# Two-layer sequence kernel: the decay broadcasts of the chunked scan written two head groups ahead, and the next chunk's loads released by other counts

## The chip, the cores and the metric

One Trainium2 chip with eight cores, in two dies of four. Each core runs the same program on its own batch element of 2048 tokens by 2048 features; nothing passes between cores. The metric is the device time in microseconds of the slowest core.

## The reference, cut to what matters

Two layers, each of an attention-like block and a feed-forward block with residuals and layer norms in front. The change touches only the block of layer 0, a Mamba-2 style state space layer. After an input projection, a short convolution and a softplus it does, in chunks of tokens, this (64 heads, 64 features per head, state size 128):

```python
dA_cum = jnp.cumsum(dt * A)                      # per head
L = exp(dA_cum[c] - dA_cum[s]) for s <= c, else 0
Y_diag = einsum('cn,sn,hcs,shp->chp', C, B, L, x * dt)
states = einsum('cn,ch,chp->hpn', B, exp(dA_cum[-1] - dA_cum), x * dt)
hprev  = hprev * exp(dA_cum[-1]) + states        # from chunk to chunk
Y_off  = einsum('cn,hpn,ch->chp', C, hprev, exp(dA_cum))
y = Y_diag + Y_off + x * D
yn = rmsnorm(y * silu(z)) ; out = yn @ out_proj_w.T
```

## The kernel before, in words

It is written by hand, engine by engine. Each engine has its own list of instructions, run in the order written, and engines wait for one another by counting semaphores: `sp` counts TensorE (PE), `sv` VectorE (DVE), `ss` ScalarE (ACT), `sq` GpSimd (POOL), and `sha[0]`, `sha[1]`, `sd`, `sg` count DMAs. Each stage takes a stretch of numbers with `reserve(n)`, so `p_g + 1` means "the first PE signal of this stage has come".

The scan stage walks over 8 chunks of 256 tokens. A chunk has four parts.

1. Loads (L786 to L803). SyncE (SP) loads the chunk's `x` (2 MB) and `z` (2 MB) into `Hbuf` and a small `dt` tile into `dtc`, which lies in `wslab`. Before, these wait until every earlier instruction of DVE, PE, ACT and POOL is done.
2. Head of the chunk (L806 to L935). DVE waits for `dtc`, makes the cumulative sum, and GpSimd writes it to DRAM and reads it back as single rows (L923, L928) into `dnslab`. DVE makes `x*dt` (L840) and `x*D` (L860), two 128x4096 operations each.
3. Sixteen head groups of four heads, g = 0 to 15 (L956 to L1085). For each:
   - PE broadcasts the rows of the cumulative sum over 128 partitions, two f32 matmuls of one row by 512 columns (L972). They go to PSUM through `pbc(g, pr)`: banks 0 and 1 for even g, bank 5 and `ptb[0]` for odd g, so there are two places in turn.
   - ACT takes for each of two halves four `Abs` with a bias (L1012) and one `Exp` (L1019), giving `d8`, which also has two places in turn (`d8p[g % 2]`).
   - DVE multiplies both halves by the masked `C*B` product into `M4` (L1030), then makes `bds4` (L1039).
   - PE takes `M4` times `x*dt` (L980, 16 matmuls), `C` times the state (L986, 2 matmuls), then `bds4` times `x*dt` (L995, 8 matmuls).
   - DVE reads those from PSUM and adds up y (L1054, L1062, L1069, twice) and the new state (L1073, L1082).
4. Tail (L1098 to L1188). GpSimd multiplies by `silu(z)` (L1104), ACT and DVE normalise, PE transposes (L1157), and the output projection runs 16 slabs of 32 matmuls (L1168) out of `dnslab`, each slab a 1 MB load by SP (L1181). DVE adds the results to the residual (L1188).

In the group loop PE's order is L972, L980, L986, L995, then the next group. L972 of group g waits for ACT's work on group g-2, for the place in PSUM. ACT waits for `p_g + 1`, the broadcast of its own group, and from g = 2 on for DVE's reading of `d8` of group g-2. All groups lie in one block with no barrier between them; every engine branches once per group.

Of the kernel before, what the change touches and what calls it, by code (L numbers as in the profile page):

```python
# [35 lines left out]
def build(blocks=ALL_BLOCKS):  # L36
# [48 lines left out]
    with ctx:  # L85
# [75 lines left out]
        sha = [SC(ctx, nc, f"sha{i}") for i in range(2)]  # L161
        sgb = [SC(ctx, nc, f"sgb{i}") for i in range(2)]
        sp = SC(ctx, nc, "sp")
        sv = SC(ctx, nc, "sv")
# [214 lines left out]
        if "l0a" in blocks:  # L379
# [377 lines left out]
            def st_row(h):  # L757
                g = h // 16
                if g < 3:
                    return stage0[32 * g:32 * g + 1, :], ones_f128[32 * g:32 * g + 1, :]  # L760
                return stage1[0:1, :], ones_f128[0:1, :]
# [7 lines left out]
                    return False  # L769
            MBLK = nc.Block()  # L770
            MBLK.__enter__()
            for cc in range(NCH):
                t0c = cc * CH
                PRV = sv.n
# [10 lines left out]
                with _SameBlk(MBLK) as blk:  # L785
                    @blk.sync  # L786
                    def _(s):
                        s.wait_ge(sv.h, PRV)
                        s.wait_ge(sp.h, PRP)
                        s.wait_ge(ss.h, PRS)  # L790
                        s.wait_ge(sq.h, PRQ)
                        s.dma_start(out=Hbuf[:, 0:8192]
                                    .rearrange("p (ct m) -> p ct m", m=4096),
                                    in_=xtm_d[t0c:t0c + CH, :]
                                    .rearrange("(ct p) m -> p ct m", p=P)
                                    ).then_inc(sha[0].h, 16)
                        s.dma_start(out=Hbuf[:, 8192:16384]
                                    .rearrange("p (ct m) -> p ct m", m=4096),
                                    in_=ztm_d[t0c:t0c + CH, :]
                                    .rearrange("(ct p) m -> p ct m", p=P)  # L800
                                    ).then_inc(sha[1].h, 16)
                        s.wait_ge(sd.h, d_c2)
                        s.dma_start(out=dtc[:, :],  # L803
                                    in_=dt_d[:, t0c:t0c + CH]).then_inc(sd.h, 16)
# [140 lines left out]
                def pbc(g_, pr):  # L945
                    if g_ % 2 == 0:
                        return pbank(pr)[:, 0:512]
                    return pbank(5)[:, 0:512] if pr == 0 else ptb0f
# [3 lines left out]
                t2s = tpool[1][:, 0:256]  # L952
                htmp = tpool[1][:, 256:512]
                NG = 16
                for g in range(NG):
                    H0 = g * 4  # L956
                    d8 = d8p[g % 2]
                    p_g = sp.reserve(4)
                    s_g = ss.reserve(10)
                    v_g = sv.reserve(12)  # L960
                    with _SameBlk(MBLK) as blk:
                        @blk.tensor
                        def _(t):
                            if g == 0:
                                t.wait_ge(ss.h, s_g)
                                t.wait_ge(sv.h, v_g)
                            elif g >= 2:
                                t.wait_ge(ss.h, s_g - 10)
                            for pr in range(2):
                                h = H0 + pr * 2  # L970
                                row, ones1 = st_row(h)
                                ins = t.matmul(pbc(g, pr), ones1,  # L972
                                               row[:, (h % 16) * 256:(h % 16) * 256 + 512],
                                               start=True, stop=True)
                            ins.then_inc(sp.h, 1)
                            t.wait_ge(sv.h, v_g + 2)
                            for hh in range(4):
                                for ch in range(2):
                                    for sh in range(2):
                                        ins = t.matmul(  # L980
                                            pbank(2)[:, (ch * 4 + hh) * 64:(ch * 4 + hh + 1) * 64],
                                            M4[sh][:, hh * 256 + ch * 128:hh * 256 + (ch + 1) * 128],
                                            Xdt[sh][:, (H0 + hh) * 64:(H0 + hh + 1) * 64],
                                            start=(sh == 0), stop=(sh == 1))
                            for ch in range(2):
                                ins = t.matmul(  # L986
                                    pbank(3)[:, ch * 256:(ch + 1) * 256],
                                    C_fm[:, t0c + ch * 128:t0c + (ch + 1) * 128],
                                    Hbf[:, H0 * 64:(H0 + 4) * 64],
                                    start=True, stop=True)  # L990
                            ins.then_inc(sp.h, 1)
                            t.wait_ge(sv.h, v_g + 4)
                            for hh in range(4):
                                for sh in range(2):
                                    ins = t.matmul(  # L995
                                        pbank(4)[:, hh * 64:(hh + 1) * 64],
                                        bds4[sh][:, hh * 128:(hh + 1) * 128],
                                        Xdt[sh][:, (H0 + hh) * 64:(H0 + hh + 1) * 64],
                                        start=(sh == 0), stop=(sh == 1))
                                if hh == 1:  # L1000
                                    ins.then_inc(sp.h, 1)
                            ins.then_inc(sp.h, 1)

                        @blk.scalar
                        def _(sc):
                            sc.wait_ge(sp.h, p_g + 1)
                            if g >= 2:
                                sc.wait_ge(sv.h, v_g - 22)
                            for sh in range(2):
# [14 lines left out]
                        def _(v):  # L1024
                            v.wait_ge(sq.h, q_c2 + 2)
                            if g >= 1:
                                v.wait_ge(sp.h, p_g - 2)
                            for sh in range(2):
                                v.wait_ge(ss.h, s_g + 5 * sh + 5)
                                v.tensor_tensor(  # L1030
# [3 lines left out]
                                        .rearrange("p (o m) -> p o m", o=1)  # L1034
                                        .broadcast_to([P, 4, 256]),
                                    op=ALU.mult).then_inc(sv.h, 1)
                            v.wait_ge(sp.h, p_g)
                            for sh in range(2):
                                v.tensor_tensor(  # L1039
                                    out=bds4[sh].rearrange("p (h m) -> p h m", m=128),  # L1040
# [4 lines left out]
                                        .rearrange("p (h o) -> p h o", o=1)  # L1045
                                        .broadcast_to([P, 4, 128]),
                                    op=ALU.mult).then_inc(sv.h, 1)
                            v.wait_ge(sp.h, p_g + 2)
                            if g >= 1:
                                v.wait_ge(sv.h, v_g - 2)  # L1050
                            for ch in range(2):
# [13 lines left out]
                                                op=ALU.add).then_inc(sv.h, 1)  # L1065
                                v.wait_ge(sv.h, v_g + 6 + 3 * ch)
                                if ch == 0:
                                    v.wait_ge(sp.h, p_g + 4)
                                v.tensor_tensor(out=y2[ch][:, H0 * 64:(H0 + 4) * 64],  # L1069
                                                in0=t1s, in1=t2s,  # L1070
                                                op=ALU.add).then_inc(sv.h, 1)
# [15 lines left out]
                P6_S = ss.n  # L1087
                P6_V = sv.n
                P6_Q = sq.n
                p_6 = sp.reserve(8)  # L1090
                s_6 = ss.reserve(6)
                v_6 = sv.reserve(10)
# [1050 lines left out]
```

## Time and profile before

| what | value |
|---|---|
| median of the runs | 13828.98 us (13821.46 to 13836.5, 2 runs) |
| profiled execution, its own time | 14022.49 us |
| its span (slowest core, core 3) | 14020.9 us |
| mean granted TensorE clock, core 3 | 0.701 of full |
| mean granted clock of die 0 / die 1 | 0.702 / 0.718 |
| busy: PE, DVE, ACT, POOL | 42%, 20%, 15%, 7% |
| first chunk's loads issued | at 3227.42 us |
| second chunk's loads issued | at 3592.55 us |
| eighth chunk's loads issued | at 5834.01 us |

The times are microseconds from the span's start. The profiled execution is one run, longer than the median of the timed runs. A row of the timeline gives start, duration, engine, source line, operation, the tiles written and read, a count, and in brackets the idle time before it with what ended it. `PEclk` is the share of the full TensorE clock that was granted.

### The profile page before, as it was taken

The numbers are of one execution on the slowest core, as the hardware profiler recorded it, in microseconds if no ns is written. First come the engines' busy times: TensorE is split into PE (matmuls) and PEld (weight loads), VectorE is DVE, ScalarE is ACT, GpSimd is POOL, SyncE is SP. The second block draws the span as 40 slices with busy tenths as digits, with TensorE's granted clock in tenths as the row PEclk, the third lists the DMA queues.
The fourth block names the chain that finished last, engine by engine and source line by source line (L and its number), as shares of the span: only waits on it lengthen the run. The fifth ranks groups of instructions, "written<-read, shape, count | busy, mean of one in ns | idle before, by whom it ended". The sixth has DMA issues, their size and how long they took to land. (4 is left out here: it accounts for less than half of the span.)

```text
span 14020.9 us, 82319 instructions; the slowest of 8 cores (13748.1 to 14020.9 us)
## 1 busy us (share of the span) xinstructions
PE 5827.1 (42%) x28710; PEld 2791.8 (20%) x28710; DVE 2804.2 (20%) x6263; ACT 2057.2 (15%) x3290; POOL 1020.2 (7%) x949
## 2 busy tenths in 40 slices
PE   0000585553444444435501524624000005988977
PEld 0000242221222222222200212211000002333433
DVE  1000202333333333322221443442000000000001
ACT  0000111113233222221100021011202101011010
POOL 1001200000000000021112001000000010000000
PEclk9999798775666655656655656656555558889898
DMA  7784121110111111120033100102678543333333
GB/s 169 170 181 93 30 60 37 36 33 14 61 61 61 61 61 61 61 72 0 0 62 62 33 0 24 36 0 55 139 152 185 135 101 106 110 126 117 131 110 142
DMA packets 669940, 1104.17 MB, mean 79 GB/s; under 512 B 489835, under 2 KB 495101, under 8 KB 630559
## 3 DMA queue, kind: packets, MB, share of 16 engines
q1 hardware_dynamic: 582384, 751.52, 17.2%
q0 software_dynamic: 87152, 347.38, 12.9%
q8 instruction: 239, 3.92, 0.1%
q14 instruction: 165, 1.35, 0.0%
HBM read 826.96 MB, written 309.59 MB: 81 GB/s over the span
## 5 line engine op out<-in xcount | busy, mean ns | idle before, releaser
L277 PE MATMUL pf<-res,ones_col 128*1 128x512 bf16 (+1 forms) x288 | 88.3, 482 | 2764.1 <-PEq L1941 1910.2
L2001 PE MATMUL pf<-xqt,wslab 128*128 128x512 bf16 x4096 | 979.6, 400 | 192.3 <-DMA wslab<-blk_up 157.1
L581 PE MATMUL pf<-Hbuf,wslab 128*128 128x512 bf16 x4224 | 986.5, 397 | 41.1 <-DMA wslab<-blk_ip 27.7
L2037 PE MATMUL pf<-Hbuf,dnslab 128*128 128x512 bf16 x4096 | 953.1, 399 | 36.0 <-DMA dnslab<-blk_dn 36.0
L277 PEld LDWEIGHTS pf<-res,ones_col 128*1 128x1 bf16 x288 | 27.9, 105 | 2826.8 <-issue 2817.7
L1168 PE MATMUL pf<-xqt,dnslab 128*128 128x256 bf16 x4096 | 522.4, 293 | 157.2 <-DMA dnslab<-blk_op 148.0
L2001 PEld LDWEIGHTS pf<-xqt,wslab 128*128 128x128 bf16 x4096 | 404.6, 101 | 768.7 <-issue 482.9
L581 PEld LDWEIGHTS pf<-Hbuf,wslab 128*128 128x128 bf16 x4224 | 428.8, 102 | 572.7 <-issue 125.7
L980 PE MATMUL pf<-Hbuf,xqt 128*128 128x64 bf16 x2048 | 129.4, 239 | 985.1 <-DVE xqt L1030 985.1
L2037 PEld LDWEIGHTS pf<-Hbuf,dnslab 128*128 128x128 bf16 x4096 | 416.5, 102 | 572.7 <-issue 245.7
L329 POOL TENSOR_TENSOR tpool<-res,lnA 128x512 bf16<-128x512 bf16 (+1 forms) x288 | 303.4, 1072 | 3022.7 <-DVE lnB L315 2972.0
L295 DVE TENSOR_SCALAR m2rows<-pf 1x512 f32<-1x512 f32 (+1 forms) x18 | 11.3, 627 | 2353.8 <-PE pf L277 2353.8
L1168 PEld LDWEIGHTS pf<-xqt,dnslab 128*128 128x128 bf16 x4096 | 423.2, 105 | 255.3 <-issue 180.8
L2048 DVE SCALAR_TENSOR_TENSOR res<-pf,dsosf,res 128x512 bf16<-128x512 f32 x64 | 48.1, 751 | 2022.2 <-PE pf L2037 2022.2
L442 PE MATMUL pf<-identf,dnslab 32*128 32x32 f32 x1 | 0.3, 283 | 959.7 <-DMA dnslab<-L_attn_norm_weight 959.7
L972 PE MATMUL pf<-dnslab,ones_f 1*128 1x512 f32 x384 | 374.0, 1109 | 54.5 <-DVE Hbuf L860 54.5
L262 ACT ACT_TABLE_LOAD x18 | 23.1, 1283 | 2514.9 <-PEq L2020 757.6
L1030 DVE TENSOR_TENSOR xqt<-xqt,wslab 128x1024 bf16<-128x1024 bf16 x256 | 177.3, 692 | 892.1 <-ACT xqt L1019 881.7
L980 PEld LDWEIGHTS pf<-Hbuf,xqt 128*128 128x128 bf16 x2048 | 112.5, 127 | 1182.8 <-issue 1182.8
L1265 PE MATMUL pf<-Hbuf,xqt 128*128 128x512 bf16 x1024 | 273.5, 438 | 114.7 <-PEq L254 96.8
L363 ACT ACTIVATE dnslab<-dnslab 128x2048 bf16<-128x2048 bf16 (+1 forms) x80 | 234.5, 2933 | 540.3 <-DMA dnslab<-L_ffn_up_weight 348.2
L591 PE MATMUL ptb<-ident,dnslab 128*128 128x128 bf16 x1024 | 94.2, 266 | 514.9 <-ACT dnslab L621 434.5
(277 smaller groups left out, 7840.5 us busy)
## 6 DMA issues: line engine op xcount, KB each, us to landing
dnslab<-blk_op SPq DMA_DIRECT2D x128, 1024.0 KB, 5.2
wslab<-blk_up SPq DMA_DIRECT2D x256, 512.0 KB, 3.9
dnslab<-blk_dn SPq DMA_DIRECT2D x64, 2048.0 KB, 7.7
dnslab<-L_attn_in_proj_w POOLq DMA_DIRECT2D x66, 512.0 KB, 6.9
pc_ip<-dnslab SPq DMA_DIRECT2D x66, 512.0 KB, 3.5
blk_ip<-Hbuf POOLq DMA_DIRECT2D x16, 2112.0 KB, 15.6
wslab<-blk_ip SPq DMA_DIRECT2D x66, 512.0 KB, 3.7
dnslab<-L_ffn_up_weight POOLq DMA_DIRECT2D x64, 512.0 KB, 6.9
```

The source lines that it names most:

```text
L277: ins = t.matmul(pbank(4)[0:1, 0:W], ones_col[:, :], res[f][:, tok0:tok0 + W], start=(f == 0), stop=(f == DF - 1))
L329: g.tensor_tensor(out=tpool[f % 2][:, 0:W], in0=res[f][:, tok0:tok0 + W], in1=lnA[:, 0:W], op=ALU.mult).then_inc(sq.h, 1)
L363: sc.sign(out=dnslab[i % 2][0:rows, 0:width], in_=dnslab[i % 2][0:rows, 0:width]).then_inc(ss.h, 1)
L581: ins = t.matmul(pbank(b)[:, 0:512], wslab[fs % 2][:, k * P:(k + 1) * P], xafull[k][:, b * 512:(b + 1) * 512], start=(k == 0), stop=(k == ...
L591: ins = t.transpose(ptb[bt][:, j * 128:(j + 1) * 128], sil_out[:, (bt * 8 + j) * 128:(bt * 8 + j + 1) * 128], ident[:, :])
L972: ins = t.matmul(pbc(g, pr), ones1, row[:, (h % 16) * 256:(h % 16) * 256 + 512], start=True, stop=True)
L980: ins = t.matmul(pbank(2)[:, (ch * 4 + hh) * 64:(ch * 4 + hh + 1) * 64], M4[sh][:, hh * 256 + ch * 128:hh * 256 + (ch + 1) * 128], Xdt[sh] ...
L1030: v.tensor_tensor(out=M4[sh].rearrange("p (h m) -> p h m", m=256), in0=d8[sh].rearrange("p (h m) -> p h m", m=256), in1=gt_sb[:, sh * 256: ...
L1168: ins = t.matmul(pbank(2 + dmc % 2)[:, 0:256], opsl[dmc % 2][:, di * 128:(di + 1) * 128], ynfm[di][:, 0:256], start=(di == 0), stop=(di == ...
L1265: ins = t.matmul(pbank(b)[:, 0:512], xq[nk][:, c0:c0 + 128], wsl[nk][:, b * 512:(b + 1) * 512], start=(nk == 0), stop=(nk == DF - 1))
L2001: ins = t.matmul(pbank(hc % 2)[:, 0:512], wslab[hc % 2][:, k * P:(k + 1) * P], xq[k][:, 0:512], start=(k == 0), stop=(k == DF - 1))
L2037: ins = t.matmul(pbank(2 + dmc % 2)[:, 0:512], dnslab[dmc % 2][:, hc * P:(hc + 1) * P], Hbuf[:, hc * 512:(hc + 1) * 512], start=(hc == 0), ...
```

## The change

Two things. In the group loop the broadcast is taken out of its own group: group 0 issues the broadcasts of groups 0, 1 and 2, and group g issues that of g+2, ahead of its own L980 matmuls, after a wait for ACT's last `Abs` of group g (`s_g + 9`). The counts of the `sp` semaphore that others wait for are kept in the dictionaries `BC`, `YD` and `SD`. And SP's loads of a chunk no longer wait for all earlier work of DVE and PE, but for the end of the previous chunk's group loop, with two added waits for the projection's slab loads.

```diff
@@ chunk loop
+            PREV_GV = None
+            PREV_GP = None
                     @blk.sync
                     def _(s):
-                        s.wait_ge(sv.h, PRV)
-                        s.wait_ge(sp.h, PRP)
+                        s.wait_ge(sv.h, PRV if PREV_GV is None else PREV_GV)
+                        s.wait_ge(sp.h, PRP if PREV_GP is None else PREV_GP)
                         s.wait_ge(ss.h, PRS)
                         s.wait_ge(sq.h, PRQ)
+                        s.wait_ge(sha[0].h, hx[0])
+                        s.wait_ge(sha[1].h, hx[1])
@@ group loop
+                def emit_bcast(t, j):
+                    for pr in range(2):
+                        h = j * 4 + pr * 2
+                        row, ones1 = st_row(h)
+                        ins = t.matmul(pbc(j, pr), ones1,
+                                       row[:, (h % 16) * 256:(h % 16) * 256 + 512],
+                                       start=True, stop=True)
+                    ins.then_inc(sp.h, 1)
+
                 for g in range(NG):
-                    p_g = sp.reserve(4)
+                    npg = 4 + (2 if g == 0 else 0) - (1 if g >= NG - 2 else 0)
+                    p_g = sp.reserve(npg)
...
                         @blk.tensor
                         def _(t):
                             if g == 0:
                                 t.wait_ge(ss.h, s_g)
                                 t.wait_ge(sv.h, v_g)
-                            elif g >= 2:
-                                t.wait_ge(ss.h, s_g - 10)
-                            for pr in range(2):
...
-                            ins.then_inc(sp.h, 1)
+                                emit_bcast(t, 0)
+                                emit_bcast(t, 1)
+                                t.wait_ge(ss.h, s_g + 9)
+                                emit_bcast(t, 2)
+                            elif g + 2 < NG:
+                                t.wait_ge(ss.h, s_g + 9)
+                                emit_bcast(t, g + 2)
                             t.wait_ge(sv.h, v_g + 2)
...
                         @blk.scalar
-                            sc.wait_ge(sp.h, p_g + 1)
+                            sc.wait_ge(sp.h, BC[g])
...
                         @blk.vector
-                                v.wait_ge(sp.h, p_g - 2)
+                                v.wait_ge(sp.h, YD[g - 1])
...
-                            v.wait_ge(sp.h, p_g)
+                            if g >= 1:
+                                v.wait_ge(sp.h, SD[g - 1])
...
-                            v.wait_ge(sp.h, p_g + 2)
+                            v.wait_ge(sp.h, YD[g])
...
-                                    v.wait_ge(sp.h, p_g + 4)
+                                    v.wait_ge(sp.h, SD[g])
```

On PE, at the start of a chunk's group loop, this stands before: the broadcast of group 0 (the two `128x512` rows that read `dnslab`), its own matmuls, then the broadcast of group 1 and its matmuls.

```order
L972 MATMUL pf<-dnslab,ones_f 128x512 [waits ss,sv]
L972 MATMUL pf<-dnslab,ones_f 128x512
L980 MATMUL pf<-Hbuf,xqt 128x64 [waits sv]
L980 MATMUL pf<-Hbuf,xqt 128x64 x15
L986 MATMUL pf<-Hbuf,bcfm 128x256 x2
L995 MATMUL pf<-Hbuf,sqs 128x64 [waits sv]
L995 MATMUL pf<-Hbuf,sqs 128x64 x7
L962 UNCONDITIONAL_BRANCH
L972 MATMUL pf<-dnslab,ones_f 128x512
L972 MATMUL ptb<-dnslab,ones_f 128x512
L980 MATMUL pf<-Hbuf,xqt 128x64 [waits sv]
```

And now, on PE at the same place (the lines are those of the changed kernel: L967 is the broadcast, L1007, L1013 and L1022 were L980, L986 and L995):

```order
L967 MATMUL pf<-dnslab,ones_f 128x512 [waits ss,sv]
L967 MATMUL pf<-dnslab,ones_f 128x512 x2
L967 MATMUL ptb<-dnslab,ones_f 128x512
L967 MATMUL pf<-dnslab,ones_f 128x512 [waits ss]
L967 MATMUL pf<-dnslab,ones_f 128x512
L1007 MATMUL pf<-Hbuf,xqt 128x64 [waits sv]
L1007 MATMUL pf<-Hbuf,xqt 128x64 x15
L1013 MATMUL pf<-Hbuf,bcfm 128x256 x2
L1022 MATMUL pf<-Hbuf,sqs 128x64 [waits sv]
L1022 MATMUL pf<-Hbuf,sqs 128x64 x7
L991 UNCONDITIONAL_BRANCH
L967 MATMUL pf<-dnslab,ones_f 128x512 [waits ss]
```

Three broadcasts stand ahead of group 0's own matmuls, the third behind a wait for ACT. From then on each group begins with the broadcast of the group two further on, so the broadcast that ACT needs next never stands behind matmuls of the group before it. The number of matmuls is the same.

On SP, at the end of one chunk and the start of the next, this stands before:

```order
L1181 DMA dnslab<-blk_op 128x4096 [waits sp] x16
L786 UNCONDITIONAL_BRANCH
L792 DMA Hbuf<-xtm_d 128x2x4096 [waits sv,sp,ss,sq]
L797 DMA Hbuf<-ztm_d 128x2x4096
L803 DMA wslab<-dt_d 64x256 [waits sd]
```

And now:

```order
L1211 DMA dnslab<-blk_op 128x4096 [waits sp] x16
L788 UNCONDITIONAL_BRANCH
L796 DMA Hbuf<-xtm_d 128x2x4096 [waits sv,sp,ss,sq,sha0,sha1]
L801 DMA Hbuf<-ztm_d 128x2x4096
L807 DMA wslab<-dt_d 64x256 [waits sd]
```

Nothing moved on SP's queue: the loads still stand behind all sixteen slab loads. Only what the first of them waits for is another: lower counts of `sv` and `sp`, and the landing of the slabs.

## Rows read from the trace of the kernel before

**Rows 1.** Windows of core 3: first chunk's groups, its output projection, the last stage.
```profile
core 3: us, PE busy (x) PEld busy (x) DVE busy (x) ACT busy (x) POOL busy (x), PEclk, DMA share, GB/s
3267.00:3483.00 216.00, 89.18 (x480) 42.79 (x480) 87.26 (x193) 102.78 (x176) 0.05 (x1) 0.50 0.00 0
3517.00:3592.00 75.00, 60.61 (x512) 50.37 (x512) 6.49 (x16) 0.00 (x0) 0.00 (x0) 0.96 0.59 207
12000.00:14020.00 2020.00, 1735.25 (x7419) 739.15 (x7416) 139.37 (x394) 172.35 (x252) 63.80 (x64) 0.87 0.36 122
```

**Rows 2.** Groups by line in the first chunk's group loop (busy, mean ns, idle).
```profile
L1030 DVE TENSOR_TENSOR xqt<-xqt,wslab 128x1024 bf16<-128x1024 bf16 x32 | 22.2, 693 | 111.4 <-ACT xqt L1019 111.4
...
L1012 ACT ACT_TABLE_LOAD x16 | 20.5, 1283 | 110.3 <-PE pf L972 56.9 <-PE ptb L972 53.4
L980 PE MATMUL pf<-Hbuf,xqt 128*128 128x64 bf16 x256 | 16.2, 239 | 123.3 <-DVE xqt L1030 123.3
```

**Rows 3.** Timeline of one head group, the second of the first chunk.
```profile
3280.10 0.43 DVE L1054 TENSOR_TENSOR tpool<-pf,lnB 128x256 bf16<-128x256 f32 x1 [0.49 <-PE pf L986]
...
3280.35 2.07 PE L972 MATMUL pf<-dnslab,ones_f 1*128 1x512 f32 x2
...
3282.22 1.91 PE L972 MATMUL ptb<-dnslab,ones_f 1*128 1x512 f32 x2
...
3283.02 0.42 DVE L1082 TENSOR_TENSOR Hbuf<-tpool,pf 128x256 bf16<-128x256 bf16 x1
3284.21 1.28 ACT L1012 ACT_TABLE_LOAD   x1 [6.59 <-PE ptb L972]
...
3289.77 1.06 ACT L1019 ACTIVATE xqt<-xqt 128x1024 bf16<-128x1024 bf16 x1
3290.93 0.69 DVE L1030 TENSOR_TENSOR xqt<-xqt,wslab 128x1024 bf16<-128x1024 bf16 x1 [1.91 <-ACT xqt L1019]
3291.54 1.28 DVE L1039 TENSOR_TENSOR sqs<-lnA,lnB 128x512 bf16<-128x512 bf16 x2
...
3291.77 1.01 PE L980 MATMUL pf<-Hbuf,xqt 128*128 128x64 bf16 x16 [7.64 <-DVE xqt L1030]
...
3293.00 0.63 PE L995 MATMUL pf<-Hbuf,sqs 128*128 128x64 bf16 x8
3293.39 0.42 DVE L1054 TENSOR_TENSOR tpool<-pf,lnB 128x256 bf16<-128x256 f32 x1 [0.56 <-PE pf L986]
...
3297.48 1.28 ACT L1012 ACT_TABLE_LOAD   x1 [6.65 <-PE pf L972]
```

**Rows 4.** Timeline, first and last work of the first chunk's group loop.
```profile
3267.18 3.75 PE L972 MATMUL pf<-dnslab,ones_f 1*128 1x512 f32 x4 [6.81 <-DVE Hbuf L860]
...
3271.00 1.28 ACT L1012 ACT_TABLE_LOAD   x1 [10.31 <-PE pf L972]
...
3482.32 0.42 DVE L1082 TENSOR_TENSOR Hbuf<-tpool,pf 128x256 bf16<-128x256 bf16 x1
```

**Rows 5.** Timeline of SP's queue at the first and the last of seven chunk boundaries.
```profile
3512.27 70.86 SPq L1181 DMA_DIRECT2D dnslab<-blk_op  x16
3592.55 0.37 SPq L792 DMA_DIRECT2D Hbuf<-xtm_d  x1
...
5750.65 72.30 SPq L1181 DMA_DIRECT2D dnslab<-blk_op  x16
5834.01 0.37 SPq L792 DMA_DIRECT2D Hbuf<-xtm_d  x1
```

**Rows 6.** Source line L1181, time from issue to landing of its 128 loads.
```profile
DMA to landing us min/median/max: 4.8/5.2/9.4
```

**Rows 7.** Timeline of DVE at the first chunk boundary.
```profile
3606.82 0.34 DVE L811 TENSOR_SCALAR m2rows<-wslab,fstat 64x256 f32<-64x256 f32 x1 [14.51 <-DMA wslab<-dt_d]
```

**Rows 8.** Timeline, a table load close behind other ACT work (layer 0's feed-forward).
```profile
6386.20 0.20 ACT L1293 ACTIVATE fstat<-fstat 128x1 f32<-128x1 f32 x1
...
6386.74 1.28 ACT L1296 ACT_TABLE_LOAD   x1 [0.34 <-DVE fstat L1310]
```

More of the change, by code:

```diff
@@ L954, in build @@
                 NG = 16
+                BC = {}
+                YD = {}
+                SD = {}
+                def emit_bcast(t, j):
[6 more added lines that the diff above has]
+                    ins.then_inc(sp.h, 1)
                 for g in range(NG):
@@ L957, in build @@
                     d8 = d8p[g % 2]
-                    p_g = sp.reserve(4)
+                    npg = 4 + (2 if g == 0 else 0) - (1 if g >= NG - 2 else 0)
+                    p_g = sp.reserve(npg)
                     s_g = ss.reserve(10)
                     v_g = sv.reserve(12)
+                    pv = p_g
+                    if g == 0:
+                        BC[0] = pv + 1
+                        BC[1] = pv + 2
+                        BC[2] = pv + 3
+                        pv += 3
+                    elif g + 2 < NG:
+                        BC[g + 2] = pv + 1
+                        pv += 1
+                    YD[g] = pv + 1
+                    SD[g] = pv + 3
                     with _SameBlk(MBLK) as blk:
@@ L966, in _ @@
                                 t.wait_ge(sv.h, v_g)
-                            elif g >= 2:
-                                t.wait_ge(ss.h, s_g - 10)
-                            for pr in range(2):
[L970 to L974, printed above, removed]
-                            ins.then_inc(sp.h, 1)
+                                emit_bcast(t, 0)
+                                emit_bcast(t, 1)
+                                t.wait_ge(ss.h, s_g + 9)
+                                emit_bcast(t, 2)
+                            elif g + 2 < NG:
+                                t.wait_ge(ss.h, s_g + 9)
+                                emit_bcast(t, g + 2)
                             t.wait_ge(sv.h, v_g + 2)
@@ L1089, in build @@
                 P6_Q = sq.n
+                PREV_GP = P6_P
+                PREV_GV = P6_V
                 p_6 = sp.reserve(8)
```

## The prediction

> **What bounds the kernel now.** I began with the windows of the stages. In the group loop of one chunk, 216 us long, no engine is busy half the time: PE 89 us, DVE 87, ACT 103, and the DMAs do nothing [rows 1]. So engines wait for one another in a ring there. The groups by line name it: PE's L980 matmuls stood idle 123 us for DVE's L1030, that operation 111 us for ACT, and ACT's table loads 110 us for PE's broadcast L972 [rows 2]. Three engines take turns, and each works once a turn.
>
> The timeline of one group gives the turn [rows 3]. PE starts the broadcast at 3280.35 and ends it at 3284.13 (3282.22 + 1.91): 3.78 us. ACT starts at 3284.21 and ends its last `Exp` at 3290.83: 6.62 us. DVE's second L1030 ends at 3291.62, PE's L980 starts at 3291.77, and its L995 ends at 3293.63, by when the next broadcast has begun. ACT's next table load is at 3297.48, a turn of 13.27 us. The parts: 3.86 from broadcast to ACT, 6.62 for ACT, 0.94 for DVE and the signal, 1.85 for the group's matmuls. The group loop of this chunk runs from 3267.18 to 3482.74, 215.6 us [rows 4].
>
> At a chunk boundary SP's last slab load is issued by 3583.13, and the next chunk's loads only at 3592.55 [rows 5]; DVE then stands idle 14.5 us for the `dt` tile, which comes last on that queue [rows 7].
>
> **The group loop after the change.** No instruction is added or dropped, only the broadcast's place. ACT of group g+1 needs its broadcast, which PE issued in group g-1, and the `d8` of group g-1, which DVE has read long before. The ring through PE is open, and three loops are left; the longest sets the turn.
>
> - ACT: 6.62 us of its own work, with a step from the last `Exp` to the next table load that the trace of before doesn't show, since there ACT always waits. Its lower end is -0.1 (two ACT operations overlap a little). For its upper end the nearest row is a table load whose idle time is 0.34 us behind the `Exp` line before it, and in that gap DVE did an operation [rows 8]. So the turn is 6.5 to 7.0; I take 6.7.
> - DVE and PE: from L1054 at 3280.10 to the end of L1082 at 3283.44, 3.34 us; two L1030 of the next group, 0.61 + 0.69 = 1.30; from the end of the second to the next L1054, 3291.62 to 3293.39, 1.77 [rows 3]. Sum 6.41 us. This is only 0.3 under ACT's turn, and L1039 (1.28) lies in the 1.77.
> - PE: 3.78 for the broadcast and 1.85 for the rest, 5.6 us.
>
> The added wait on PE has the group's own matmuls queued behind it. The last `Abs` of group g is done as the second `Exp` starts, 5.56 us into ACT's turn (3289.77 - 3284.21). The broadcast of g+2 then holds PE until 5.56 + 0.1 + 3.78 = 9.4, while `M4` is ready some 1.0 after ACT's end, at 7.6, or when DVE comes to it. L1054 follows 1.62 us after L980's start (3291.77 to 3293.39), at 11.1. That is later in the turn than before, but in the same place in every group, so it shifts DVE and doesn't lengthen ACT's turn: `M4` of the next group is at 11.1 + 3.34 + 1.30 = 15.7, which is 9.0 in its own turn, ahead of the broadcast's end at 9.4. The margin is 0.4 us. ACT needs `M4` of g-2 only and is never held.
>
> With turn P the loop of a chunk is: 3.82 us to ACT's start [rows 4], 15 turns, and a tail. In group 13 L1054 is at 11.1; groups 14 and 15 have no broadcast in front, so `M4` of 14 ends at 9.0 in its turn and its L1054 comes 1.77 later, at 10.8, 4.1 in turn 15. DVE is free at 7.4, ends `M4` of 15 at 8.7, starts L1054 at 10.5 and ends at 13.8. In all 3.8 + 15 P + 13.8 = 118.1 us at 6.7, against 215.6: 97.5 saved, times 8 chunks 780 us. The bounds of the turn give 756 to 804.
>
> PE will be busy 5.6 of 6.7 us there, where it was busy 41% at a granted clock of 0.50; the projection, 81% busy, had 0.96 [rows 1]. So the clock may rise from 1.2 to 2.4 GHz in the group loop. It would shorten the broadcasts, which ACT does not wait for, and DVE's loop by a few tenths; I count it as nothing.
>
> **The loads.** SP is still in its own order behind the slab loads, and the new waits want slab 15 landed. Landing takes 5.2 us (4.8 to 9.4) [rows 6]. From the end of issuing to the next chunk's loads it is 9.4 us at the first boundary (3583.13 to 3592.55) and 11.1 at the last (5822.95 to 5834.01) [rows 5], 10.2 in the mean. So the loads go 5 us earlier, and DVE's 14.5 us shrink by as much: nothing else is on that queue then, and DVE's L1188 for the last slab still comes before the tile. Seven boundaries make 35 us, with bounds 6 and 38 from the landing's ends. The wait does not vanish: 9 us of it stay. The first chunk gains nothing.
>
> **Sum.** 780 + 35 = 815 us. The profiled execution of 14022 would come to 13207. The median of the runs is 13829, 193 less; the group loop stands at clock 0.50 in the trace and should hold the same time in either, so I take the same 815 off: 13014 us. The projection's time hangs on the other cores' loads at that moment; it has 75 us in one chunk [rows 1], and a few per cent either way over 8 chunks is some 25 us, which I put at nothing and into the range.
>
> **The rivals.**
>
> 1. The table load costs more when it isn't hidden. Each group has one, 1283 ns, sixteen in a chunk [rows 2]; before, ACT had waited 6.6 us ahead of each, which can hide a pause of any such size. If a pause as long as the load itself shows, the turn is 6.62 + 1.28 = 7.9, the loop 136.1, the gain 636 + 35, the time 13158. Against it: 0.34 us is all there is ahead of the table load behind ACT work of its own, with a DVE operation in it [rows 8]. 6%.
>    The Trainium skill, "ScalarE: Activation LUTs", section "What ACT_TABLE_LOAD costs", has a rule that speaks for this rival: beside the load of about 1283 ns, every switch costs a drain of about 1380 ns. By that rule the turn would be estimated at 8.0 and the time at about 13170. The load's length agrees with the trace; a drain of that size does not show in rows 8, where only one small operation was in flight.
> 2. The loops do not come apart: the broadcast in front of L980 stays in series with DVE's loop, because PE comes to it late. Then the turn is 6.41 + 3.78 = 10.2, the loop 170.6, the gain 360 + 35, the time 13434. For it: the margins of 0.3 and 0.4 us are thin. Against it: the broadcast waits only for ACT, and PE is free of the matmuls of group g-1 at 4.6 in turn g (9.4 + 1.9 - 6.7), before the 5.56 at which it is let go. 4%.
> 3. The change does not do what it says, since some count still holds ACT until a later PE signal. Only the loads gain: 13794. The order on PE speaks against it. 1%.
> 4. Slower: the denser work costs the die its clock later. The last stage is 2020 us at a granted clock of 0.87, with PE busy 86% [rows 1]. Were it at 0.50 throughout, it would be 2020 x 0.87 / 0.50 = 3515, 1495 longer, and the time 14509. It decides from a clock of 0.62 on (2020 x 0.87 / 0.62 - 2020 = 815). Against it: busy stages have the higher clock in this trace, not the lower. 1%.
>
> **How the numbers follow.** The forecast, ACT's turn as the bound, has 88%. Its own range is 13014 - 24 - 25 to 13014 + 24 + 25 + 29 for late landings, about 12965 to 13090. I widen it to 12940 and 13120, for a step between ACT's turns of up to 1 us in place of 0.34 (15 x 0.8 x 8 = 96 us) and a spread of runs; what is left out is rivals 1 and 2 and a little more. A measurement of this kernel can tell about 2% from no change, 277 us. The forecast, rival 1 and rival 2 (2.9% off) are all faster by more; rival 3 is within 2%, and so is part of what lies around rival 2; rival 4 is slower. Faster 0.97, same 0.02, slower 0.01.
>
> **What would show it.** In the profile after: ACT's table loads 6.6 to 6.8 us apart, in place of 13.27, with next to no idle time ahead of them; their idle sum in a chunk from 110 us to about 10, nearly all before the first. DVE's L1030 idle mostly gone. PE's own matmuls start as the broadcast of g+2 ends. The chunk's first broadcast to its last L1082 in 118 us. SP's next loads some 5 us after the last slab load, DVE idle about 9 us for the tile. The chunk period falls from 372 (3227.42 to 5834.01 over seven, from the table and rows 5) to about 270. A turn near 8 with idle ahead of the table loads is rival 1; a turn near 10 with ACT waiting for PE is rival 2; turns of 6.7 with another total would mean that something outside the loop took or gave.

## The result and the profile after

The changed kernel took 13161 us in the median of eleven runs (13020 to 13356). The kernel before, run beside it until it had ten runs, took 13969 us in the median (13799 to 14177). The ratio is 0.942, with a 95% interval of 0.935 to 0.949. The ratio leaves out the long runs, most of them with one die held back at a lower clock, while the medians and ranges given here hold all runs. So the change makes the kernel 5.8% faster; the medians differ by 807 us, where 815 were forecast. The forecast time, 13014, and its range, up to 13120, were too low, and so was the number they started from: the two runs shown before, 13821 and 13837, lie near the fast end of the ten.

In the changed kernel the broadcast is L967, ACT's `Abs`, `Exp` L1039 and L1046, DVE's `M4` L1057, the first read of PE's results L1082, and PE's own matmuls L1007, L1013 and L1022. The windows of core 3 answer to [rows 1]: the group loop of the first chunk and its projection.

```profile
3266.00:3383.00 117.00, 88.46 (x480) 43.73 (x479) 84.55 (x192) 102.78 (x176) 0.00 (x0) 0.50 0.00 1
3418.00:3495.00 77.00, 61.39 (x512) 50.95 (x510) 6.38 (x15) 0.00 (x0) 0.00 (x0) 0.95 0.60 204
```

The same work (ACT 102.78 us in both) stands in 117 us where it stood in 216. ACT is busy 88% of it. The groups by line over this loop answer to [rows 2]:

```profile
L1057 DVE TENSOR_TENSOR xqt<-xqt,wslab 128x1024 bf16<-128x1024 bf16 x32 | 20.7, 685 | 10.2 <-ACT xqt L1046 10.0 <-issue 0.2
...
L1039 ACT ACT_TABLE_LOAD x16 | 20.5, 1283 | 10.6 <-PE pf L967 10.3
L1007 PE MATMUL pf<-Hbuf,xqt 128*128 128x64 bf16 x256 | 16.5, 241 | 9.1 <-DVE xqt L1057 9.1
```

The three idle sums that made the ring, 123, 111 and 110 us, are 9, 10 and 11, and ACT's 10.3 all stand ahead of the chunk's first group. One turn in the timeline, to be held against [rows 3]:

```profile
3282.74 1.28 ACT L1039 ACT_TABLE_LOAD   x1
...
3288.30 1.06 ACT L1046 ACTIVATE xqt<-xqt 128x1024 bf16<-128x1024 bf16 x1
...
3288.36 3.75 PE L967 MATMUL pf<-dnslab,ones_f 1*128 1x512 f32 x4 [1.07 <-ACT xqt L1039]
...
3289.38 1.28 ACT L1039 ACT_TABLE_LOAD   x1
...
3292.04 1.03 PE L1007 MATMUL pf<-Hbuf,xqt 128*128 128x64 bf16 x16
...
3293.67 0.42 DVE L1082 TENSOR_TENSOR tpool<-pf,lnB 128x256 bf16<-128x256 f32 x1 [0.90 <-PE pf L1013]
...
3294.94 1.06 ACT L1046 ACTIVATE xqt<-xqt 128x1024 bf16<-128x1024 bf16 x1
...
3296.01 1.28 ACT L1039 ACT_TABLE_LOAD   x1
```

The table loads are 6.63 us apart (3289.38 to 3296.01), and each begins 0.01 to 0.02 us after the `Exp` before it (3288.30 + 1.06 = 3289.36). The broadcast starts as the second `Exp` does, and PE's L1007 as the broadcast ends. The loop runs from the first broadcast to DVE's last operation, whose end is at 3382.89 (3382.47 + 0.42), 117.2 us later; GpSimd's product follows 0.2 us behind it, as before:

```profile
3265.65 5.45 PE L967 MATMUL pf<-dnslab,ones_f 1*128 1x512 f32 x6 [6.81 <-DVE Hbuf L864]
...
3382.47 0.42 DVE L1110 TENSOR_TENSOR Hbuf<-tpool,pf 128x256 bf16<-128x256 bf16 x1
```

On SP's queue at the first chunk boundary, with DVE's wait behind it, to be held against [rows 5, 7]:

```profile
3475.41 9.79 SPq L1211 DMA_DIRECT2D dnslab<-blk_op  x3
3491.38 0.37 SPq L796 DMA_DIRECT2D Hbuf<-xtm_d  x1
```

```profile
3505.90 0.34 DVE L815 TENSOR_SCALAR m2rows<-wslab,fstat 64x256 f32<-64x256 f32 x1 [10.16 <-DMA wslab<-dt_d]
```

From the last slab's issue to the next loads it is 6.2 us (3485.20 to 3491.38) in place of 9.4, and DVE's idle time for the tile 10.2 in place of 14.5. Over the eight chunks that idle time went from 125.6 to 87.0 us.

The stages of core 3, in windows, show where the whole difference lies. The scan stage of the kernel before, and of the one after:

```profile
3227.00:6199.00 2972.00, 1316.50 (x8608) 832.13 (x8608) 987.14 (x1896) 918.50 (x1512) 152.43 (x72) 0.59 0.16 58
```

```profile
3226.00:5362.00 2136.00, 1287.48 (x8608) 828.61 (x8608) 965.82 (x1896) 918.55 (x1512) 152.44 (x72) 0.65 0.23 80
```

It lost 836 us (2972 - 2136). What is ahead of it took as long as before (3226 against 3227), and what is behind it, 14020.9 - 6199 = 7822 and 13195.0 - 5362 = 7833 us, did too. The 836 are three parts. In the group loops the time from ACT's first `Abs` to GpSimd's product went from 210.5 to 112.2 us in the mean of eight chunks, 787 in all. DVE's wait for the tile gave 39. The projection, from its first slab load to DVE's last addition, was 1.2 us shorter in the mean of the eight chunks, 10 in all; that is this one execution, as the experiments show.

### The profile page after: what moved, and what is told of

It is laid out like the page before. It is cut to its first block and busy times, and to the rows that moved or that the text cites. A ratio compares the mean times of both kernels' runs of the same rounds, so it can differ in the third digit from the quotient of the medians.

```text
span 13195.0 us, 82327 instructions; the slowest of 8 cores (12981.3 to 13195.0 us)
## 1 busy us (share of the span) xinstructions
PE 5840.5 (44%) x28710; PEld 2797.0 (21%) x28710; DVE 2782.8 (21%) x6263; ACT 2057.4 (16%) x3290; POOL 1020.2 (8%) x949
## 5 line engine op out<-in xcount | busy, mean ns | idle before, releaser
L967 PE MATMUL pf<-dnslab,ones_f 1*128 1x512 f32 x384 | 367.7, 1096 | 184.1 <-ACT xqt L1039 129.7
L262 ACT ACT_TABLE_LOAD x18 | 23.1, 1283 | 2501.6 <-PEq L2050 747.2
L1880 ACT ACT_TABLE_LOAD x64 | 82.1, 1283 | 1487.5 <-DVE fstat L1853 1487.5
L2043 ACT ACTIVATE Hbuf<-pf,usf 128x512 bf16<-128x512 f32 x256 | 175.9, 687 | 873.9 <-PE pf L2031 873.8
L1039 ACT ACTIVATE xqt<-pf,wslab 128x256 bf16<-128x256 f32 x768 | 306.1, 470 | 1.5
```

Source lines behind the costliest of these rows:

```text
L967: ins = t.matmul(pbc(j, pr), ones1, row[:, (h % 16) * 256:(h % 16) * 256 + 512], start=True, stop=True)
L1039: sc.activation(out=d8[sh][:, hh * 256:(hh + 1) * 256], in_=pbc(g, hh // 2)[:, (hh % 2) * 256: (hh % 2) * 256 + 256], func=AF.Abs, bias=m2 ...
L2043: sc.activation(out=Hbuf[:, hc * 512:(hc + 1) * 512], in_=pbank(hc % 2)[:, 0:512], func=AF.Relu, scale=usf[:, hc:hc + 1]).then_inc(ss.h, 1)
```

## The experiments

All kernels from here on load the weights of the layers in their own order in place of transposed. Those whose label begins with c_ leave out everything behind the scan block, as the first expectation says; those with w_ have all stages. They are compared with each other and not with the whole kernel.

**The cut kernel before.**

```diff
-ALL_BLOCKS = ("l0a", "l0f", "l1a", "l1f")
+ALL_BLOCKS = ("l0a",)
```

> The kernel before, cut to layer 0's scan block: the feed-forward of layer 0 and both blocks of layer 1 are left out, and the two weights of the block are loaded in their own order in place of transposed, so their elements stand in other places. It is the yardstick for the runs that follow. My theory, that nothing in the scan stage hangs on what is left out: the turn of the group loop is 13.27 us and the chunk period about 372 us, as in the whole kernel; and the spread of its executions is small, under 60 us, since the clock differences that made the whole kernel spread by 380 us lie in the later stages. Rival: the spread is made in the scan block too, over 150 us here.

Measured: 6264 to 6392 us in four runs, a turn of 13.27 us, a chunk period (from one chunk's first load to the next chunk's) of 368.8. The scan stage does not hang on what is left out. The spread was 127 us, between the two figures: part of it is made inside this block too.

**The cut changed kernel.**

> The changed kernel, cut in the same way. My theory: turn 6.64 us, 98 us less per chunk and about 35 us for the loads, so 800 to 840 us less than the cut kernel before. Rival, that part of the 836 us which the scan stage lost in the whole kernel was made by the state of the chip in that one execution: under 780 us.

Measured: 5464 to 5599 us in four runs; the fastest of each 801 us apart (6264 and 5464). In the profiled executions the period is 268.4, 100.4 us less, or 803 over eight chunks. The theory holds; the gain belongs to the scan stage itself.

**The broadcasts alone** (SP's waits as in the kernel before).

> Cut kernel with only the broadcasts two groups ahead; SP's loads wait as in the kernel before. My theory: turn 6.64 us, 98 us less per chunk, 787 us less than the cut kernel before; DVE's idle time for the dt tile at 14.5 us per boundary. Rival, that the loads carry over 60 us of the gain: under 770 us less.

Measured: turn 6.64 us; ACT's first `Abs` to GpSimd's product 112.15 us in the mean against 210.49, so 98.3 per chunk and 787 in all; fastest run 5519, which is 746 less than the fastest cut kernel before. DVE waits 16.3 us for the tile in the mean, as before the change (15.5). The stage's own rows carry the theory. By the fastest runs alone it would be the rival's case, but by the medians, 6351 and 5561, the two are 790 us apart, and c_before's own four runs spread over 127 us. Whole times can't decide over the 41 us in question; the loop's rows do.

**The loads alone** (the broadcasts in their own group).

> Cut kernel with only SP's other waits; the broadcasts stay in their own group. My theory: turn 13.27 us as before, DVE's idle time for the dt tile from 14.5 to about 10 us at seven boundaries, 30 us less in all. Rival, that the loads disturb the last slabs of the projection, so that it takes longer by as much as they gain: no time saved and the same chunk period.

Measured: 6242 to 6287 us; fastest 22 us under the cut kernel before's. Turn 13.26. The idle time for the tile fell from 15.5 to 11.5 us in the mean, 31.6 in all, as forecast. But the chunk period did not fall, 369.0 against 368.8, as the rival had it, since the projection took 88.0 us per chunk against 82.8. Does one come from the other? Over the first seven chunks of the profiled executions the projection took 86.2, 82.8, 86.6 and 85.6 us where SP's old waits stood (before, c_before, c_broadcasts_alone, w_before), and 83.9, 85.3, 88.0, 84.9, 85.2, 84.5, 85.6 and 84.5 where the new ones stood (after, c_after, this run, c_one_ahead, c_half_exp, c_one_act_block, c_dt_first, w_after): means of 85.3 and 85.2. The projection moves by some us from execution to execution whatever SP waits for, and nothing shows that the loads disturb it. For the whole time 32 us are too few to tell.

**One group ahead in place of two.** The count `s_g - 1` is ACT's last `Abs` of the group before; the counts of the signals follow suit and are left out here.

```diff
                                 emit_bcast(t, 0)
                                 emit_bcast(t, 1)
-                                t.wait_ge(ss.h, s_g + 9)
-                                emit_bcast(t, 2)
-                            elif g + 2 < NG:
-                                t.wait_ge(ss.h, s_g + 9)
-                                emit_bcast(t, g + 2)
+                            elif g + 1 < NG:
+                                t.wait_ge(ss.h, s_g - 1)
+                                emit_bcast(t, g + 1)
```

> Cut kernel with each broadcast one group ahead in place of two. My theory: PE ends the matmuls of group g-1 9.4 us into that group's turn and the broadcast for g+1 3.8 us later, at 13.2, just twice ACT's turn of 6.62, so ACT still sets the turn: 6.6 to 6.8 us, and the time stays within 30 us of the cut changed kernel but for the spread of runs. Rival, that the second step ahead is what takes PE out of the ring: turn over 7.5 us, ACT waiting for PE's broadcast over 0.8 us in each group.

Measured: turn 6.64 us, time 5436 in its one run, loop one us shorter than with two (111.1 against 112.1). The timeline of PE shows why ACT is not held; in this kernel L971 is the broadcast and L1008, L1014, L1023 the group's own matmuls:

```profile
3239.44 3.78 PE L971 MATMUL pf<-dnslab,ones_f 1*128 1x512 f32 x4
3244.28 1.01 PE L1008 MATMUL pf<-Hbuf,xqt 128*128 128x64 bf16 x16 [1.06 <-DVE xqt L1058]
...
3245.52 0.63 PE L1023 MATMUL pf<-Hbuf,sqs 128*128 128x64 bf16 x8
3246.08 2.07 PE L971 MATMUL pf<-dnslab,ones_f 1*128 1x512 f32 x2
3247.95 1.91 PE L971 MATMUL ptb<-dnslab,ones_f 1*128 1x512 f32 x2
```

```profile
3250.00 1.28 ACT L1040 ACT_TABLE_LOAD   x1
```

The broadcast ends at 3249.86, 0.14 us before the turn of ACT that waits for it starts with its table load. One step ahead is enough, with 0.14 us to spare; now PE waits for DVE's `M4` (1.06 us), no longer the other way round. What counted was the broadcast's place in front of the group's own matmuls.

**Half the Exp.**

```diff
-                                sc.activation(out=d8[sh][:, :], in_=d8[sh][:, :],
+                                sc.activation(out=d8[sh][:, 0:512], in_=d8[sh][:, 0:512],
```

> Cut changed kernel with each Exp over 512 of its 1024 columns, so that half of the decay stays without its exponential; ACT's work of a turn falls by 2 x 512 x 0.83 ns = 0.85 us, to 5.8 us. My theory: ACT set the turn and the loop of DVE and PE comes next, 6.41 us by the prediction's sum and 6.3 us by the last group of the changed kernel's trace; the turn falls to 6.3 to 6.4 us, no further. Rival, that DVE's loop is looser than that and ACT still bounds: turn 5.8 us. Second rival, that DVE and PE already set the turn: it stays at 6.64.

Measured: both figures, one after the other. ACT's table loads in the first chunk are 5.78 to 5.79 us apart for seven turns, then, past one of 6.05, 6.30, but for one of 6.55. In the timeline of ACT:

```profile
3253.54 1.28 ACT L1043 ACT_TABLE_LOAD   x1
...
3259.32 1.28 ACT L1043 ACT_TABLE_LOAD   x1
...
3271.16 1.28 ACT L1043 ACT_TABLE_LOAD   x1 [0.28 <-DVE xqt L1061]
...
3277.45 1.28 ACT L1043 ACT_TABLE_LOAD   x1 [0.53 <-DVE xqt L1061]
```

ACT runs ahead at its own 5.8 us until its two `d8` places are full, then waits 0.53 us a turn for DVE's `M4` two groups back. So DVE and PE turn at 6.30 us and are the next bound. The loop took 107.7 us in place of 112.1, so ACT set the turn in the changed kernel, as forecast, and only 0.34 us of it can be had from ACT alone.

**ACT's groups in one block.** ACT's instructions of all sixteen groups are written in one loop, in one block, with the same waits.

```diff
-                        @blk.scalar
-                        def _(sc):
-                            sc.wait_ge(sp.h, BC[g])
...
+                    @blk.scalar
+                    def _(sc):
+                        for g in range(NG):
+                            s_g, v_g = SG[g], VG[g]
+                            H0 = g * 4
+                            d8 = d8p[g % 2]
+                            sc.wait_ge(sp.h, BC[g])
...
```

> Cut changed kernel with ACT's part of all sixteen groups of a chunk in one block, so without a branch per group. My theory: the table load at the start of each group is there because each group is a block of its own; 16 per chunk become 1, ACT's own work falls from 6.64 to 5.35 us, and the turn is then set by DVE and PE at 6.3 to 6.4 us: 15 x 0.3 x 8 = 36 us less than the cut changed kernel. Rival, that the loads come from the change between Abs and Exp: still 16 per chunk and no change in the turn.

Measured: one table load per chunk's group loop, 8 in all in place of 128. DVE now sets the turn; its timeline:

```profile
3254.72 0.42 DVE L1071 TENSOR_TENSOR tpool<-pf,lnB 128x256 bf16<-128x256 f32 x1 [0.56 <-PE pf L1019]
...
3261.02 0.42 DVE L1071 TENSOR_TENSOR tpool<-pf,lnB 128x256 bf16<-128x256 f32 x1 [0.56 <-PE pf L1019]
```

The turn is 6.30 us. The loop takes 108.1 in place of 112.1, 32 us over the chunks; the fastest runs are 49 us apart (5415 and 5464). The loads came from the start of a block, not from the change between `Abs` and `Exp`. Taking 1.28 us from each of ACT's turns gave 0.34.

**The dt tile first.**

```diff
+                        s.wait_ge(sd.h, d_c2)
+                        s.dma_start(out=dtc[:, :],
+                                    in_=dt_d[:, t0c:t0c + CH]).then_inc(sd.h, 16)
                         s.dma_start(out=Hbuf[:, 0:8192]
...
-                        s.wait_ge(sd.h, d_c2)
-                        s.dma_start(out=dtc[:, :],
-                                    in_=dt_d[:, t0c:t0c + CH]).then_inc(sd.h, 16)
```

> Cut changed kernel with the dt tile's load issued ahead of the x and z loads. My theory: DVE's idle time of 10.9 us per chunk is the tile standing behind 4 MB on the queue; it lands some 2.5 us after its issue, the chunk's head runs beside the x load, and the product with x then waits for x (8.9 us to landing). The chunk gets 9 to 12 us shorter, 70 to 95 us in all. Rival, that the 4 MB take their time whatever the order and x lands later by as much: under 20 us gained.

Measured: DVE's idle time for the tile 11.9 us per chunk down to 1.3, 85 us in all; fastest run 5368, 95 less than the cut changed kernel. The timeline of DVE at the first boundary, in this kernel L819 is the head's first operation and L848 the product with x:

```profile
3438.78 0.42 DVE L1222 TENSOR_TENSOR res<-pf,res 128x256 bf16<-128x256 f32 x1 [4.26 <-PE pf L1202]
3439.45 0.34 DVE L819 TENSOR_SCALAR m2rows<-wslab,fstat 64x256 f32<-64x256 f32 x1 [0.24 <-DVE res L1222]
...
3446.04 4.42 DVE L848 TENSOR_TENSOR Hbuf<-Hbuf,lnA 128x4096 bf16<-128x4096 bf16 x1
```

The tile is there before DVE's last addition is done. The one part that went otherwise: L848 does not wait for x, which was issued at 3435.39 and landed 8.4 us later, at 3443.8; the head's other work is long enough. The second half of the change, SP's earlier release, had been worth 39 us; the order of three loads on the same queue is worth twice that.

**Together**, with one more edit: DVE's product of the state and its decay moves in front of the wait for PE's results.

```diff
+                            v.wait_ge(sv.h, v_g)
+                            v.wait_ge(ss.h, s_c2 + 3)
+                            v.tensor_tensor(
+                                out=htmp.rearrange("p (h m) -> p h m", m=64),
...
                             v.wait_ge(sp.h, YD[g])
```

> Cut changed kernel with one ACT block per chunk, the dt tile first, and in each group DVE's product of the state with its decay (L1101) put in front of the wait for PE's L1013. My theory: with the table loads gone DVE and PE set the turn at 6.3 us, and the moved operation fills idle time in front of L1082, so the turn falls to about 6.0 us: from ACT's start to the GpSimd product 103 to 104 us in place of 112.1, and the tile's 9.6 us per chunk on top, together 135 to 150 us less than the cut changed kernel. Rival, that DVE's own work (5.8 us busy) and the steps between its operations hold the turn at 6.3 us: 108 us from ACT's start to the product, 110 us less in all.

Measured: 5306 to 5434 us, fastest 158 under the cut changed kernel's, where 135 to 150 were forecast. The timeline of DVE on the slowest core:

```profile
3245.74 0.42 DVE L1067 TENSOR_TENSOR tpool<-Hbuf,wslab 128x256 bf16<-128x256 bf16 x1
...
3246.39 0.42 DVE L1081 TENSOR_TENSOR tpool<-pf,lnB 128x256 bf16<-128x256 f32 x1 [0.22 <-PE pf L1019]
...
3252.35 0.42 DVE L1081 TENSOR_TENSOR tpool<-pf,lnB 128x256 bf16<-128x256 f32 x1 [0.22 <-PE pf L1019]
```

The moved operation (L1067) fills the idle time in front of L1081, of which 0.22 us is left, and the turn is 5.96. From ACT's first `Abs` to the product it is 102.7 us; the period is 249.9 against 268.4.

**The whole kernels**, for the spread and for the version that beats both.

> The kernel before with all its stages; only the weights are loaded in their own order in place of transposed, so their elements stand in other places. Yardstick for the next two. My theory of the missed range: executions of one kernel differ by up to 300 us and more because the granted clock of one die or the other drops in the dense stages behind the scan, so this one spreads by over 150 us over its executions, two to three times what the cut kernel did, and the extra time of a slower die lies in the feed-forward of layer 1. Rival: the spread is made in the scan block, and the whole kernel spreads no more than the cut one (127 us).

> The changed kernel with all its stages and the weights in their own order. My theory: the gain is a fixed 800 to 840 us in the scan stage whatever the state of the clock, so the fastest execution of this and of the kernel before in the same form differ by that. Rival: the denser scan stage costs the later stages clock, and the difference is under 770 us.

> All stages, with the three further edits of the run together on top of the change. My theory: it beats both kernels, by 135 to 150 us against the changed one and 940 to 980 us against the one before. Rival: the shorter scan is given back in the later stages, under 80 us against the changed one.

| kernel | runs | fastest | median | slowest |
|---|---|---|---|---|
| w_before | 8 | 13754 | 13888 | 13997 |
| w_after | 5 | 12900 | 13037 | 13217 |
| w_together | 4 | 12779 | 12886 | 13061 |

The change is worth 854 us by the fastest runs and 851 by the medians, above the 800 to 840 forecast by less than these runs scatter; nothing shows that any of it is given back later. The three further edits give 122 and 151 us on top (135 to 150 were forecast): by the medians w_together is 1.2% faster than w_after, below what these runs can surely tell, and by the stage's own rows (102.7 against 112.3 in the loop, 1.2 against 11.1 for the tile) it is 9.6 and 9.9 us per chunk, 156 in all. Against the kernel before in the same form it is 976 us by the fastest runs and 1002 by the medians, where 940 to 980 were forecast. The whole kernels spread by 242, 317 and 282 us over their executions, the cut ones by 45 to 163 (c_before 127, c_after 136): about twice. The theory that the cut kernel would hardly spread (under 60 us) fell with c_before.

## Why the prediction was right and wrong

**The ring and its opening: right.** Each step came out in the trace. ACT's step from one turn to the next was bounded between -0.1 and 0.34 us and taken at 0.08; it is 0.02 (6.64 against 6.62). The broadcast holds PE until the forecast moment: L1007 follows the table load of its turn by 9.30 us (3292.04 - 3282.74), where 9.4 stood. Chunk loop 117.2 against 118.1 us; saved 98.3 per chunk against 97.5. One sum in it is off and did no harm: at a turn of 7.0 a chunk's loop saves 93 us and the eight 744, not the 756 that stand as the lower bound. The rise of the clock that was counted as nothing did not come: it stayed at 0.50 in the loop.

**DVE's loop at 6.41 us: right in kind, 0.1 too long.** Taken from the timelines of c_one_act_block and c_half_exp the whole loop is 6.30. The 1.77 us from `M4` to L1054 came out (3259.25 to 3261.02 in c_one_act_block); but the sum laid its parts end to end, and there the next `M4` starts 0.08 us before the last operation ahead of it has ended (3257.97 against 3258.05). It was also right that this loop is close behind ACT's.

**The loads: right.** 35 us were forecast, 38.6 were measured on DVE's wait, and where 9 us were said to stay, 9.8 stayed in the mean of the seven boundaries (7.9 to 11.8). What the prediction named, the tile last on its queue, it did not follow further: its order was worth more than its release.

**The table load's pause (rival 1): refuted.** The 128 loads have 84.6 us of idle time ahead of them in all, and 82.5 of it is the eight chunks' first ones waiting for PE; the other 120 have 0.02 us each. The Trainium skill, "ScalarE: Activation LUTs", section "What ACT_TABLE_LOAD costs", prices a drain of about 1380 ns beside a switch to another set. By that rule the turn would have been 8.0 us. Here the load takes 1283 ns, as the page has it, and no pause of that size stands with it. But `Abs` and `Exp` alternate within a group without a load, so the load at the next group's start probably fetches the set that is in place, which is no switch in the page's sense; the trace doesn't name the sets.

**The series (rival 2), no effect (rival 3): refuted** by the turn. **The clock lost later (rival 4): refuted as a price of the change**, since the stages behind the scan took 7822 us on core 3 before and 7833 after, and w_after keeps the gain.

**The base and the spread: wrong, and this is the step that failed.** "The median of the runs is 13829 ... so I take the same 815 off: 13014 us." A median of two runs 15 us apart was taken for the kernel's time, and the range, 12940 to 13120, made of the step's bounds, the projection and "a spread of runs" without a number of its own: of the 106 us above the forecast, the step of up to 1 us alone takes 96, which leaves 10 for the spread. The warning stood in the table: the profiled execution was 193 us longer, with one die at a clock of 0.702 and the other at 0.718. Ten runs put the median at 13969, 140 us higher; eleven of the changed kernel spread over 336 us. Three more sets of runs of the kernel before, made beside the experiments, have medians of 14003, 13987 and 13997 us, and none of their 25 runs is under 13932. So the first two runs were low ones, by chance or by their chip, which the record does not name. 13969 - 815 = 13154 is 7 us from the measured median, but so close a hit is luck: the interval of the ratio alone is some 90 us to either side, and the saving itself shows as 836 us in the scan stage of the traces, 803 by the periods of the cut kernels and 851 by the medians of the whole ones in the other form. The loop's saving is the same on both dies of the profiled executions, 98.3 us per chunk on core 3 and 98.2 on core 6, and their spans are not.

Where a die of lower clock loses its time can be read inside one execution of the changed kernel. The four passes of the last feed-forward on core 3 of die 0, and on core 6 of die 1, in windows of the same work:

```profile
10823.00:13084.00 2261.00, 2013.28 (x8334) 840.42 (x8334) 107.84 (x171) 217.53 (x317) 56.33 (x50) 0.88 0.36 120
```

```profile
10764.00:12881.00 2117.00, 1857.17 (x8350) 803.27 (x8350) 110.55 (x188) 217.29 (x317) 56.84 (x51) 0.95 0.39 129
```

144 of the 214 us between these cores' spans (13195.0 and 12981.3) lie in this stage, at a granted clock of 0.88 against 0.95. SP's queue on core 3 shows single passes that are long, not one slower pace throughout:

```profile
11102.83 205.61 SPq L2056 DMA_DIRECT2D dnslab<-blk_dn  x16
11381.67 254.25 SPq L2018 DMA_DIRECT2D wslab<-blk_up  x64
11646.09 244.95 SPq L2056 DMA_DIRECT2D dnslab<-blk_dn  x16
```

The down-projection took 205.6 us in one pass and 245.0 in the next, and again 204.6 and 242.1; on core 6 all four took 203.6 to 204.3. The scan's groups take the same on both cores, 112.2 us from ACT's first `Abs` to GpSimd's product. It is not this stage alone: in the kernel before, the same two cores are 273 us apart, 108 of them in this stage and 161 between the scan and it. And in w_before this stage is 111 us longer on core 7 than on core 3 (2366 against 2255), while core 3 has the longer span, so the expectation there that the extra time lies in the feed-forward of layer 1 holds only in part. Why a die's clock falls for a while was not tried and stays open.

## What to carry to other kernels

When the windows of a stage show no engine half busy and the waits go round in a circle, look for the one operation in the circle that needs nothing of it, and write it ahead of the waiting one; one step ahead can be enough. Then sum the loops that remain before counting on a further gain: here the next one was 0.34 us behind, and taking 1.28 us from each of ACT's turns gave only that. A saving can be forecast from one execution to within a few per cent of itself (815 here, against 803 to 851), while the time cannot be to the same number of us: take its base and its range from the spread of executions, and where the profiled run stands far from the two timed ones, or its dies differ in clock, that distance, here 193 us, is the least the range must hold.

## What was not expected of the hardware

- TensorE's granted clock stayed at 0.50, the 1.2 GHz level, in the group loop of the changed kernel, although PE was busy 88.5 of 117 us, 76%, and in c_one_act_block with 84.0 of 105 us, 80%, in the window below. The projection of the changed kernel, busy 61.4 of 77 us, also 80%, had 0.95. Two thirds of the loop's busy time are one-row f32 broadcasts; whether that is the reason was not tried.

```profile
3225.00:3330.00 105.00, 83.99 (x467) 40.60 (x467) 81.35 (x184) 83.08 (x161) 0.00 (x0) 0.50 0.00 1
```

- In the group loop a table load of 1283 ns stands at the start of each group's block of ACT's program, 128 in all, though `Abs` and `Exp` alternate within a block without one; with a chunk's groups in one block there is one per chunk, 8 in all.
- The 64 KB tile issued behind the 4 MB on the same queue lets DVE start 13.5 us after its issue (3492.36 to 3505.90). Issued ahead of them, at 3434.89 in c_dt_first, it no longer holds DVE, whose last addition ends 4.3 us later.
